# The scores of an attention computed in column tiles of 32 key columns

### Which function is being tuned?

```python
q, k, v = (qkv[:, 0], qkv[:, 1], qkv[:, 2])        # 8 heads, d = 32, hw = 4096
...
q = _l2norm(q)
k = _l2norm(k)
attn = jnp.einsum('bhsd,bhtd->bhst', q, k) * temperature[None]
attn = jax.nn.softmax(attn, axis=-1)
out = jnp.einsum('bhst,bhtd->bhsd', attn, v)
```

### Which lines change?

Each score product of 128 key columns is issued as four products of 32 key columns, one for each column tile of the array, with the same 512 queries as the moving operand. Each writes 32 partitions of the same PSUM bank. The tile form is that of the values' products and of the sums. Keys, queries, type, semaphores and order of the units stay as they are.

```diff
--- before.py
+++ after.py
@@ -584,9 +584,10 @@
                 at = 2 * (place(u) % RING_S)
                 for a in range(2):
                     k = 2 * (u % (2 * GROUPS)) + a
-                    last = nc.tensor.matmul(ps[:, at + a, :], kst[hb][:, P * k:P * k + P],
-                                            qst[hb][:, 2048 * half + 512 * (u // (2 * GROUPS)):][:, 0:512],
-                                            start=True, stop=True)
+                    for j in range(4):
+                        last = nc.tensor.matmul(ps[32 * j:32 * j + 32, at + a, :], kst[hb][:, P * k + 32 * j:P * k + 32 * j + 32],
+                                                qst[hb][:, 2048 * half + 512 * (u // (2 * GROUPS)):][:, 0:512],
+                                                start=True, stop=True, tile_position=(0, 32 * j))
                 last.then_inc(s_ready, 1)
 
             def weighted(n, hb, g):
```

### What does the profiler show before the change?

One profiled execution on the slowest core, in us unless ns is written; L12 is line 12 of the kernel. 1 busy time (PEld: TensorE's weight loads), 2 busy tenths in 40 slices (PEclk: granted clock), 3 DMA queues, 4 the chain that ended last, 5 costly groups with the idle time before them and its releaser, 6 DMA issues. The chain is left out here.

```text
span 3014.2 us, 58694 instructions
## 1 busy us (share of the span) xinstructions
PE 2808.8 (93%) x18114; PEld 1687.4 (56%) x18114; DVE 2332.6 (77%) x4825; ACT 2157.9 (72%) x3183; POOL 942.5 (31%) x875
## 2 busy tenths in 40 slices
PE   5889999999999999997879999999999976999998
PEld 2422222222222222223459889889889875999998
DVE  7848888788878888886576777777777755999997
ACT  1269999899989999994017777777777764777775
POOL 1300000000000000000004445445445454999997
PEclk9989999999999999999889999999999987999999
DMA  2289101010101010001400000000000015777775
GB/s 106 77 241 300 29 1 29 2 29 1 29 2 29 1 29 1 1 1 60 126 9 14 26 22 25 25 22 25 26 22 24 27 46 156 226 225 225 227 221 129
DMA packets 169303, 212.16 MB, mean 70 GB/s; under 512 B 15872, under 2 KB 153472, under 8 KB 167040
## 3 DMA queue, kind: packets, MB, share of 16 engines
q1 hardware_dynamic: 154560, 190.32, 20.8%
q0 software_dynamic: 14528, 19.40, 3.2%
HBM read 133.49 MB, written 76.19 MB: 70 GB/s over the span
## 5 line engine op out<-in xcount | busy, mean ns | idle before, releaser
L489 ACT ACTIVATE big<-ps,big 128x1024 f32<-128x1024 f32 x1024 | 1068.4, 1126 | 113.1 <-PE ps L587 113.1
L587 PE MATMUL ps<-big 128*128 128x512 f16 x2048 | 557.9, 384 | 17.1 <-DMA big<-qk_scr 13.0
L600 PE MATMUL ps<-big 128*32 128x512 f32 x4096 | 545.9, 605 | 20.3 <-ACT big L477 20.3
L544 DVE TENSOR_TENSOR big<-big 128x1024 f32<-128x1024 f32 x320 | 393.1, 1228 | 192.9 <-ACT big L489 172.1
L587 PEld LDWEIGHTS ps<-big 128*128 128x128 f16 x2048 | 146.7, 97 | 654.9 <-ACT big L489 427.4
L1028 POOL TENSOR_TENSOR w_parts<-extra,w_parts 128x512 fp32r<-128x512 f32 x256 | 328.7, 1289 | 442.1 <-ACT w_parts L1218 439.2
L546 DVE TENSOR_TENSOR big<-big 128x1024 f32<-128x1024 f32 x320 | 397.0, 1241 | 11.0
L453 POOL COPY big<-big 128x512 f32 (+1 forms) x16 | 9.8, 613 | 1203.9 <-DVE big L527 1203.9
L1620 POOL TENSOR_TENSOR e_parts<-big,e_parts 128x512 fp32r<-128x512 f32 x228 | 306.8, 1827 | 29.6 <-ACT e_parts L1713 29.6
L1083 PE MATMUL ps<-v_hi,w_parts 128*128 128x256 f32 x1024 | 305.9, 299 | 0.0
L1202 ACT ACTIVATE big<-ps 128x512 f32<-128x512 f32 x256 | 149.6, 596 | 215.0 <-PE ps L1085 180.0
(11 more groups left out here) (202 smaller groups left out, 5900.1 us busy)
## 6 DMA issues: line engine op xcount, KB each, us to landing
big<-w_in SPq DMA_DIRECT2D x78, 1024.0 KB, 7.2
x_slots<-big SPq DMA_DIRECT2D x34, 1040.0 KB, 12.8
big<-qk_scr SPq DMA_DIRECT2D x64, 256.0 KB, 6.5
big<-x_slots SPq DMA_DIRECT2D x39, 260.0 KB, 2.7
qk_scr<-big SPq DMA_DIRECT2D x64, 128.0 KB, 1.9
big<-b_in SPq DMA_DIRECT2D x39, 128.0 KB, 8.1
big<-x_in SPq DMA_DIRECT2D x8, 512.0 KB, 7.9
big<-xT_in SPq DMA_DIRECT2D x4, 1024.0 KB, 10.1
```

Of the source, the lines that this page charges most:

```text
L489: nc.scalar.activation(probs[:, g % RING_P, 2 * (u % 2):2 * (u % 2) + 2, :], ps[:, at:at + 2, :], ACT.Exp, bias=bound[hb]).then_inc(exp_do ...
L544: nc.vector.tensor_tensor(out=tmp[g % 2], in0=a, in1=b, op=ALU.add).then_inc(sum_done, 1)
L587: last = nc.tensor.matmul(ps[:, at + a, :], kst[hb][:, P * k:P * k + P], qst[hb][:, 2048 * half + 512 * (u // (2 * GROUPS)):][:, 0:512], s ...
L600: last = nc.tensor.matmul(ps[32 * j:32 * j + 32, PS_O, :], vh[hb][:, 4 * r + j, :], probs[:, g % RING_P, j, :], start=(r == 0), stop=(r == ...
```

### What were the times without the change?

| | before |
|---|---|
| median of 3 runs | 3013.11 us (3012.16 to 3013.41) |
| profiled execution, own time | 3016.03 us |
| its span in the profile | 3014.2 us |
| granted TensorE clock, mean | 0.978 |
| busy: PE, DVE, ACT, POOL | 93%, 77%, 72%, 31% |
| score products (L587), PE busy | 557.9 us, 2048 instructions |
| values' products (L600), PE busy | 545.9 us, 4096 instructions |
| sums on TensorE (L612), PE busy | 136.4 us, 1024 instructions |
| exponentials (L489), ACT busy | 1068.4 us, 1024 instructions |

### Did it help?

The edit saved 3.0% of the run time.

The kernel takes 2923.05 us (2920.05 to 2923.64) against 3012.64 us before, a ratio of 0.9701 (95% interval 0.9684 to 0.9717): 89.6 us faster. The profiled execution's span goes from 3014.2 to 2921.6 us. All of that lies between the first and the last exponential of the first attention, which start at 178.3 and 1381.8 us before and at 178.2 and 1289.1 us after: 1203.5 us become 1110.9, 92.6 us less. The granted TensorE clock is 1.00 in this stretch of both kernels, the 2.4 GHz level, so the clock is no part of it.

A forecast was written before the change was run, and what follows sets the result against it. The prediction took TensorE to hold up ScalarE in the first attention; with ScalarE setting the pace, at most 0.76 us times 128, 97 us, would go. Keeping three quarters, 73 us, it forecast 2940 us, range 2905 to 2992.

The forecast's parts named there:

- The gap belongs to the change of form: First attention, TensorE: each switch between whole-array score products and column tiles leaves a gap, 0.24 us a pair.
- Four pieces of 32 columns run together as long as one product of 128: Score products on TensorE: four products of 32 columns, side by side, take the 0.215 us of one of 128.
- The rival: Score products: load and product each need the f32 pitch, 0.124 us; 0.50 us a product, near 3450 us; slower 0.12.
- TensorE's sum for four steps: First attention: TensorE needs 8.94 us for four steps before the change, 7.74 us without the 1.20 us of switches.
- ScalarE then sets the pace: First attention after the change: ScalarE needs 8.65 us for four steps against TensorE's 7.74 us.
- The size: The forecast gain in the first attention: 73 us, three quarters of at most 97 us.
- ScalarE's need for four steps: First attention: eight exponentials at 1.04 us and 0.30 us more, 8.65 us in all.
- The bound: First attention: the most the change could gain, 0.76 us for four steps times 128, or 97 us.
- three quarters: Share of the 97 us kept as gain, 73 us, because some waits remain at sums, folds and ends of runs.

### Why was the prediction right?

The main cause: before the change TensorE, which set the stage's pace (it waited for 24.3 of 1203.5 us), alternated between products of the whole array and products in column tiles of 32, and each pair of switches took about 0.24 us beyond the streaming of the products. With the scores in the tile form of the other products these gaps are gone, and the stage goes from TensorE's pace to ScalarE's. Two steps (two groups of 512 keys, one of them with the block of sums that TensorE computes in every fourth) went from 5.03 to 4.30 us of TensorE, and the exponentials' stretch from 1203.5 to 1110.9 us, which is the whole of the span's 92.6 us.

- *The gap belongs to the change of form.* Right. With score products in two pieces of 64 columns, a third form, the gaps stayed and the kernel took 3023.25 us against 3012.64 before. With one whole-array product and four pieces of 32 in each score unit (256 keys) there were more switches, and it took 3063.53 us although half of the products had the new form. In that kernel a change of type in one form left no gap (0.22 to 0.23 us from start to start), a change of form in one type did (0.32 to 0.33). The Trainium skill ("TensorEngine Tiling (Array Packing)", Key Properties) says that a change of tiling mode drains the engine; the trace agrees, and gives the price of a pair here, 0.22 to 0.24 us between whole array and tiles of 32. What the array does inside the gap no trace shows; that a block's first weight load runs 0.21 to 0.43 us ahead of it in the changed kernel, and not at all where the form changes (0.00 to 0.01 us with the pieces of 64), is what can be seen.
- *Four pieces of 32 columns run together as long as one product of 128.* Right: eight take 0.43 us, as two did by themselves. The rival, that each piece needs the pitch of the f32 ones (0.124 us) and the kernel slows to about 3450 us, fell: the pitch is 0.054 us. The f32 products' pitch was set by their longer streaming and by the gap; without the gap it is 0.86 / 8 = 0.108 us. TensorE's sum for four steps (eight score units, four blocks of values' products, one of sums) came out as forecast: three steps of 1.72 us and one of 2.58 make 7.74 us.
- *ScalarE then sets the pace.* Right in the main: with 55 us of score products added to TensorE the changed kernel lost only 17 us, at the steps with sums, where TensorE delivers two units 1.50 us apart instead of 1.29. But TensorE is nearer to its limit than the prediction had it, because its sum of 7.74 us leaves out the folds, in which TensorE gathers a run's results for DVE once in each of 16 runs: 16 times 1.72 us, or 0.21 us for four steps. And the fold is where most of ScalarE's remaining time goes. Its products hold the next score unit up for 1.72 us; then DVE transposes the two banks of the score ring late, TensorE waits for that (17.3 us in 15 times over the stage), and it runs behind for several units, while ScalarE waits for each. Around the fold at 677 us six such waits make 2.17 us.
- *The size: 73 us forecast, 89.6 us measured.* The term that was mis-sized is ScalarE's need for four steps, 8.65 us (eight exponentials and half a copy). It was taken from the mean in the kernel before, 1.04 us for each exponential, in which waits broke the row of exponentials. A broken row costs more than its waits. Timeline, ACT, of the kernel before, 1290 to 1308 us:

```profile
1292.84 0.60 ACT L477 ACTIVATE big<-ps 128x512 f32<-128x512 f32 x1
1293.32 5.14 ACT L489 ACTIVATE big<-ps,big 128x1024 f32<-128x1024 f32 x5
1298.80 1.11 ACT L489 ACTIVATE big<-ps,big 128x1024 f32<-128x1024 f32 x1 [0.34 <-PE ps L587]
1300.25 7.14 ACT L489 ACTIVATE big<-ps,big 128x1024 f32<-128x1024 f32 x7 [0.34 <-PE ps L587]
```

  An exponential alone takes 1.11 us, and each further one in an unbroken row adds 1.00 (five take 5.14 us, seven 7.14), since one starts before the last has ended. The Trainium skill ("ScalarE: Activation LUTs", What ACT_TABLE_LOAD costs) says that activations back to back overlap by about 93 ns; the trace has 0.11 us. With 1.00 us for each exponential and 0.48 us from a copy's start to the next exponential, one copy in sixteen, four steps need 8 x 1.00 + 0.24 = 8.24 us; they took 9.40 (1203.5 us over 128). The bound was then (9.40 - 8.24) x 128 = 148 us and not 97. The share that the prediction kept, three quarters, was too high: 92.6 of 148 us came, 63 per cent. The two errors go opposite ways, so that the forecast came as near as it did is in part luck. The pace is now 8.68 us for four steps (1110.9 us over 128), and 0.44 us of them, 56 us in all, are still waits and broken rows; about 42 us of these lie around the folds.

### What carries over to other kernels?

Where TensorE alternates between two shapes of product, read the starts: if a block is longer than its streaming by the same amount whether it holds two products or four, the amount belongs to the switch, and giving all products one tile form takes it away, even where the form is no faster by itself. Pieces count only if they are of the same form as their neighbours: 64 columns beside 32 gained nothing, and mixing the forms cost 51 us. And size the next engine's floor from what one more instruction adds to an unbroken stretch of it (1.00 us here), not from its mean while it waits (1.04).

### What did the runs show of the hardware that was not expected?

- A switch between column tiles of 64 and of 32 costs about as much as one between the whole array and tiles of 32: two score products in pieces of 64 take 0.55 us to the start of the f32 block, two whole ones 0.54, and 0.43 of either is streaming.
- A change between f16 and f32 products costs nothing in one tile form: 0.43 and 0.86 us from start to start, alternating.
- Four column tiles let four times as many f16 instructions through without loss: 8192 score products of 32 columns have 571.7 us of PE busy time over the stage, where 2048 of 128 columns had 557.9. Their 8192 weight loads are hidden under the products. The Trainium skill ("TensorEngine Tiling (Array Packing)", Restrictions and Gotchas) says that column tiling gives up the fast weight load; in this kernel's time nothing of that shows. A load of 32 columns lasts 97 ns, as long as one of 128 columns before the change; whether that is the reason, no run here shows.
